# Router logits with the gate's columns as weights and the tokens moving, with a copy and a transpose behind them

### Which function is being tuned?

```python
mod = (silu(c) @ wmod).reshape(16, 6, 1, 1024)       # sa, ca, ga, sb, cb, gb; |ga|, |gb| floored at 0.25
h = layernorm(x) * (1 + ca) + sa
x = x + ga * (running mean over time of h)           # x: 16 x 2048 x 1024, fp32
h = layernorm(x) * (1 + cb) + sb
logits = h @ gate_w.T                                # 8 experts
probs = softmax(logits); weights, selected = top_k(probs, 2)
out = sum over the 2 selected e of weight[e] * (h @ expert_w[e].T + expert_b[e])
x = x + gb * out
```

### What does the change do?

In `logits` the two operands of the eight matmuls are swapped: the gate's 8 columns of a chunk are loaded, and the 128 tokens move, so that the result has 8 partitions and 128 elements. A new step of ScalarE, `logit_rows`, copies it from PSUM to SBUF; it stands between `copies(s-1)` and `expo(s-2)`. A new step of TensorE, `back`, transposes it to 128 partitions and 8 elements, where `pick` reads it; it stands between `cum(s+1)` and `flip(s)`.

```diff
+    lgT = sb("lgT", [E, 128])
+    pG = ps[6]
...
         def logits(i):
             s = i % 2
             pe.wait_ge(S["a_cp"], 2 * (i + 1))
             if i:
-                pe.wait_ge(S["v_sm"], 6 * (i - 1) + 2)
+                pe.wait_ge(S["a_lg"], i)
             for k in range(KC):
-                ins = mm(pL[:, 0:E], hT[:, s * D + k * 128: s * D + (k + 1) * 128],
-                         gateT[:, k * E:(k + 1) * E],
+                ins = mm(pG[0:E, 0:128], gateT[:, k * E:(k + 1) * E],
+                         hT[:, s * D + k * 128: s * D + (k + 1) * 128],
                          start=(k == 0), stop=(k == KC - 1))
             ins.then_inc(S["p_lg"], 1)
+
+        def back(i):
+
+            pe.wait_ge(S["a_lg"], i + 1)
+            if i:
+                pe.wait_ge(S["v_sm"], 6 * (i - 1) + 2)
+            tr(pL[:, 0:E], lgT[:, :], cst[0:E, C_IDN:C_IDN + E]).then_inc(S["p_bk"], 1)
...
             if s + 1 < NT:
                 cum(s + 1)
+            if 1 <= s <= NT:
+                back(s - 1)
             if s < NT:
                 flip(s)
...
         def pick(i):
-            ve.wait_ge(S["p_lg"], i + 1)
+            ve.wait_ge(S["p_bk"], i + 1)
...
+        def logit_rows(i):
+            ac.wait_ge(S["p_lg"], i + 1)
+            if i:
+                ac.wait_ge(S["p_bk"], i)
+            eng.copy(lgT[:, :], pG[0:E, 0:128]).then_inc(S["a_lg"], 1)
...
             if 1 <= s <= NT:
                 copies(s - 1)
+                logit_rows(s - 1)
             if s >= 2:
                 expo(s - 2)
             if 0 <= s < NT:
                 norm(s)
```

More of the change, by code:

```diff
@@ L152, in build_nc @@
     vf = vals.bitcast(F32)
-    names = ("p_mod p_tri p_lo p_tr p_lg p_rk p_rest p_T p_mA p_mB "
+    names = ("p_mod p_tri p_lo p_tr p_lg p_bk p_rk p_rest p_T p_mA p_mB "
              "v_pro v_st1 v_st2 v_rs v_xm v_mul v_ev v_sm v_gt v_pos v_sc v_G v_o "
-             "a_silu a_abs a_sq a_z a_ex a_cp a_hc a_t0 g_xb g_h1 "
+             "a_silu a_abs a_sq a_z a_ex a_cp a_lg a_hc a_t0 g_xb g_h1 "
              "d_const d_cc d_wm0 d_wm1 d_wm2 d_x0 d_x1 d_x2 d_xs0 d_xs1 d_hs0 d_hs1 d_hs2 "
```

### What does the profiler show before the change?

One profiled execution on the slowest core, in us unless ns is written; L12 is line 12 of the kernel. 1 busy time (PEld: TensorE's weight loads), 2 busy tenths in 40 slices (PEclk: granted clock), 3 DMA queues, 4 the chain that ended last, 5 costly groups with the idle time before them and its releaser, 6 DMA issues.

```text
span 1667.4 us, 14263 instructions; the slowest of 8 cores (1639.7 to 1667.4 us)
## 1 busy us (share of the span) xinstructions
PE 1465.2 (88%) x4120; PEld 723.8 (43%) x4120; DVE 708.3 (42%) x1416; ACT 323.3 (19%) x472; POOL 679.3 (41%) x558
## 2 busy tenths in 40 slices
PE   5895877777777549999999999999999999999996
PEld 2342444344444324444444444444444444444442
DVE  0105777877778523333332333332433232433332
ACT  0001333344434311111111111111111111111110
POOL 0002445555444334444434444434544434544441
PEclk9786677877777669999999999999999999999998
DMA  7679466755554113333264433355433355333334
GB/s 235 222 240 299 117 114 114 130 114 124 106 131 107 64 51 107 108 114 97 84 241 133 139 101 102 102 181 182 127 100 114 105 187 179 117 122 106 101 90 137
DMA packets 73149, 222.70 MB, mean 134 GB/s; under 512 B 31200, under 2 KB 31328, under 8 KB 68704
## 3 DMA queue, kind: packets, MB, share of 16 engines
q0 software_dynamic: 55440, 134.08, 25.1%
q1 hardware_dynamic: 15616, 65.17, 16.7%
q10 hardware_dynamic: 2016, 22.55, 4.0%
HBM read 462.72 MB, written 71.58 MB: 320 GB/s over the span
## 4 chain that ended last, share of the span: by engine, by line
PE 72%; DMA 7%; issue 7%; POOL 6%; DVE 5%; ACT 2%; ACTq 0%; DVEq 0%; POOLq 0%; SPq 0%
PE ps L261 55%; PE ps L215 6%; PE ps L178 5%; PE ps L241 4%; POOL h L649 4%; DMA wsl<-wmod 2%; DMA hG<-h1s,lt 2%; POOL slots L656 2%; PE ps L204 2%; PE ps L187 2%; ACT hT L551 2%; DMA xt<-x 1%; DMA out<-yb,lt 1%; DVE prod L393 1%; DVE st L333 1%
## 5 line engine op out<-in xcount | busy, mean ns | idle before, releaser
L261 PE MATMUL ps<-wsl,hT 128*128 128x512 f32 x2272 | 990.0, 594 | 3.0 <-DMA wsl<-WA,widx 1.9
L261 PEld LDWEIGHTS ps<-wsl,hT 128*128 128x128 f32 x2272 | 427.0, 191 | 515.1 <-issue 515.0
L482 DVE TENSOR_TENSOR yb<-ps,wsl 128x512 f32<-128x512 f32 x142 | 91.5, 686 | 579.3 <-PE ps L261 493.3
L587 ACT COPY hT<-ps 128x512 f32<-128x512 f32 x142 | 76.4, 589 | 838.8 <-PE ps L241 786.1
L696 POOL DMA_INDIRECT xr<-out,lt x71 | 74.4, 1048 | 349.5 <-DMA out<-yb,lt 349.2
L215 PE MATMUL ps<-gateT_s,hT 128*128 128x8 f32 x512 | 99.5, 332 | 63.3 <-ACT hT L551 56.2
L656 POOL DMA_INDIRECT slots<-vals,posI x64 | 69.5, 1085 | 208.2 <-DVE vals L402 198.0
L720 POOL DMA_INDIRECT wsl<-WB,widx x71 | 94.2, 1326 | 139.2 <-DVE yb L482 117.2
L643 POOL TENSOR_TENSOR xb<-xt,bbc 128x1024 f32<-128x1024 f32 x32 | 75.1, 2348 | 148.5 <-DMA xt<-x 121.5
L491 DVE TENSOR_TENSOR yb<-yb,xr 128x1024 f32<-128x1024 f32 x71 | 87.0, 1226 | 114.2 <-DMA xr<-out,lt 108.2
L178 PE MATMUL ps<-wsl,lhsC 128*128 128x512 f32 x192 | 105.8, 723 | 27.9 <-DMA vals<-vals 14.9
(11 more groups left out here) (80 smaller groups left out, 965.6 us busy)
## 6 DMA issues: line engine op xcount, KB each, us to landing
wsl<-wmod ACTq DMA_DIRECT2D x11, 1536.0 KB, 8.4
xt<-x SPq DMA_DIRECT2D x32, 512.0 KB, 8.3
out<-x SPq DMA_DIRECT2D x32, 512.0 KB, 7.7
h1s<-h SPq DMA_DIRECT2D x32, 512.0 KB, 7.3
wsl<-wmod SPq DMA_DIRECT2D x5, 1536.0 KB, 8.1
wsl<-WB SPq DMA_DIRECT2D x1, 2560.0 KB, 30.6
wsl<-WB ACTq DMA_DIRECT2D x1, 2560.0 KB, 22.6
wsl<-WA SPq DMA_DIRECT2D x1, 2048.0 KB, 23.9
```

Source lines behind the costliest of these rows:

```text
L261: ins = mm(pY[s][og][:, :], hT[:, s * D + k * 128: s * D + (k + 1) * 128], wsl[:, s * WS + k * D + og * 512: s * WS + k * D + og * 512 + 512],
L482: tt(yb[:, o:o + 512], pY[s][og][:, :], wsl[:, s * WS + 8 * D + og * 512: s * WS + 8 * D + og * 512 + 512], ALU.add).then_inc(sem, 1)
```

### How fast was the old version?

| what | value |
|---|---|
| time before, three runs | 1788.97 us median, 1658.29 to 1799.27 us |
| the profiled execution's own time | 1668.96 us |
| its span on the slowest core | 1667.4 us |
| spans of the 8 cores | 1639.7 to 1667.4 us |
| TensorE busy | 1465.2 us, 88% |
| VectorE busy | 708.3 us, 42% |
| GpSimd busy | 679.3 us, 41% |
| ScalarE busy | 323.3 us, 19% |
| TensorE weight loads | 723.8 us, 43% |

### What was predicted before the run?

The prediction took a ring of waits in the loop, with no engine full, as the bound; 2.0 us a tile x 31 tiles = 62 us, added to the median of 1788.97, gave 1851 us, range 1690 to 1875 us.

### What happened to the run time?

The edit cost 2.8% of the run time.

The changed kernel is slower: 1.028 times the time of the kernel before (95% interval 1.024 to 1.031). Its median is 1705.53 us (1697.25 to 1711.55, four runs); the kernel before, with one run added, has 1658.29, 1672.25, 1788.97 and 1799.27 us. Against the mean of 1658.29 and 1672.25, 1665.3 us, the median is 40 us longer, a ratio of 1.024 and so at the lower end of the interval, and the two profiled executions, from which the rows are taken, lie 43 us apart (1668.96 and 1711.55).

The account below looks back on a forecast made before the run.

Parts of the forecast that it names:

- sum of 62 us: In the loop over tiles: the predicted slowdown, 2.0 us a tile times 31 tiles.
- added to the median: Last step of the forecast: the 62 us put on the earlier kernel's median of 1788.97 us, giving 1851 us.
- both branches return to the logits: In the loop: later reciprocal (1.8 to 1.9 us) and later scaling (about 2.1 us) both delay the logits, 2.0 us a tile.
- the ring: Loop's cycle of waits, 13.65 us between logits starts: logits (3.55 us), rank, place, enlist, shift, flip, copies.
- Nothing gained: In the logits: swapped passes stream as many columns, 2048, so 3.3 to 3.6 us were expected against 3.55 us.
- The strongest way to no slowdown: In the logits: higher clock gives 2.16 instead of 3.55 us, returning 1.4 us a tile, near 1808 us; within 2%, chance 0.2.
- the table load: On ScalarE before the exponential: 1.28 us, formerly run during the logits, now expected after them and the new copy.
- The small transpose of the swapped result cost nothing: On TensorE in the loop: the added transpose stands where TensorE waits for shift, so no cost was expected.

### Why was the prediction right in its mechanism and wrong in its level and size?

The main cause of the measured outcome is the place of the new copy in ScalarE's list. Behind the copies of the transposed tile and ahead of the exponential and the norm, it makes these two, with the exponential's table load, wait for the end of the logits. That was forecast, and it is shown from both sides: the kernel before with nothing added but such a wait and a tiny copy took 1.029 times its time (1706.8 against 1658.1 us on the slowest core compared), and the changed kernel with its copy moved behind the norm took 0.989 (1639.3 us).

**The level: wrong.** The prediction added its sum of 62 us to the median of before, 1788.97 us, and gave 1851 us. The step that failed is "added to the median": the trace that it argued from was of an execution of 1668.96 us, a fourth run of before came out at 1672.25, and the changed kernel took 1705.53 us. Of the distance of 145 us, 124 are the difference between the median of before and 1665.3 us, the mean of its two shorter times (1658.29 and 1672.25), and no effect of the change. A sum read from one execution belongs on that execution's time: 1668.96 + 62 = 1731 us would have been 1.5% off. The stated range of 1690 to 1875 us holds the 1705.53 only because it was drawn over both levels of the kernel before; that is width, not insight.

**The size: 2.0 us a tile forecast, 1.45 measured.** Two delays were summed. VectorE's reciprocal, which reads the exponential's sum, was to come 1.8 to 1.9 us later behind the logits' end, and came 2.21 - 0.28 = 1.93 later; its scaling, which reads the norm, was to come 2.1 later, and came 3.35 - 1.20 = 2.15 later. Both were sized well. What failed is the step "both branches return to the logits", which took the full delay as a lengthening of the ring, the cycle of waits from one tile's logits to the next's. The prediction had that ring go from the transpose of the normed tile straight to its copies into SBUF. But in ScalarE's list a square root with a table load of its own stands before these copies, and it waits for VectorE's statistics, which follow VectorE's eviction. Before, the eviction waited 0.43 us a tile for the triangular sums of the running mean (mean of all cores); that slack stood behind the scaling and was used up first. In the mean of tiles 5 to 27 on all cores the period grew by 1.36 us: 1.93 at the reciprocal, 0.53 given back between the start of the transpose and the copies, 0.31 given back by shorter logits (3.21 to 2.90 us), and the other hand-overs together 0.27 longer. With the old operands and the wait alone, the scaling came 2.0 us later, the eviction's wait was gone as well, and the period grew by 1.66.

**"Nothing gained" by the swap: right for the logits at a given clock, wrong for the loop.** The swapped logits take 3.57 us at the lower clock against 3.55, and 1.91 at the higher against 1.92, as the count of columns said. But with the copy out of the way, at the end of ScalarE's list, the period fell from 13.15 to 12.57 us, 31 x 0.58 = 18 us, and the measured gain was 18.8 us. Over tiles 5 to 27 on cores 4 to 7 the period fell by 0.76 us: the copies started 0.50 us earlier behind the transpose, the logits 0.12 us earlier behind the copies, and the logits took 0.29 us less, as more of them ran at the higher clock; the reciprocal came 0.14 us later. The first and largest part comes from the triangular sums: their group of four passes took 3.5 us in the kernel before and 3.7 with the wait alone, where the weight loads of 128 columns stayed, and 2.1 to 2.3 us in all four kernels with 128 moving columns, so that VectorE's eviction had no longer to wait for them. The prediction had no term for the sums, since it only asked what the higher clock would do within the logits.

**The strongest way to no slowdown** was that moving columns bring the higher clock already within the logits, worth 1.4 us a tile. Part of that came: 99 of 256 groups of logits took under 2.6 us after the change, 79 before, and in tiles 5 to 28 alone 68 of 192 against 34, which makes most of the 0.31 us above. The larger effect lay one step later, in the triangular sums. There the later scaling gave part back: in the changed kernel TensorE idles 3.2 us a tile before the second sums of the running mean, and their group behind that idle time took 2.8 us against 2.4 before and 2.0 with the copy moved behind the norm.

**Of the 1.93 us at the reciprocal, the table load is the largest term.** With the table fetched ahead of the wait by an extra exponential that nobody reads, the reciprocal came 0.80 us behind the logits' end, 1.41 us earlier, and the kernel took 1.008 times the time of before. The Trainium skill, in "ScalarE: Activation LUTs", section "Step-by-step: what each stage is for", says that the compiler places a table load right before an activation whose function set isn't active; this trace agrees, with the load at 422.26 us, behind the copy's wait, and the exponential at 423.56.

**The small transpose of the swapped result cost nothing**, as said: the transpose of the normed tile, which follows it on TensorE, starts 0.16 us behind the end of GpSimd's addition in the changed kernel and 0.15 before, and with the copy moved and the small transpose in place the kernel was faster than before.

### What carries over to other kernels?

A step added to an engine that is 20% busy is not free if it waits: everything behind it in that engine's list waits too. Ask what stands behind the new wait, and put the step behind whatever doesn't need it, here behind the norm, which turned 1.028 times the time of before into 0.989. A table load counts as such a follower, since it isn't fetched until the engine comes to it; and a delay on one branch is to be cut by the waits that already stand on that branch, here 0.43 us of about 2. Add a predicted difference to the time of the execution from which it was read, not to a median of times that lie 8% apart.

### What did the runs show of the hardware?

- Identical fp32 groups of 4 passes of 512 columns took 1.96 us or 3.75 us, 16 passes of 128 columns 1.91 or 3.57 us, at the two levels of the granted clock (2.4 and 1.2 GHz). Sixteen passes with weight loads of 128 columns and 8 moving took the same, 1.92 and 3.55 us: whichever operand had the 128 columns, the group cost as much.
- The level of a group went with what TensorE did just before it. Behind sixteen passes with 8 moving columns the triangular sums ran at the lower one (mean 3.5 us the group; 1 of 256 groups under 2.6 us), behind sixteen passes with 128 moving columns, as long or shorter, mostly at the higher (2.3 us in the changed kernel; 226 of 256); the granted clock of a stretch of the loop was 0.66 with the wait and the old operands and 0.89 with the new operands and the copy out of the way. The Trainium skill, in "TensorE: Matmul & The Clock Gate", section "What's actually happening", puts it as "the default state is throttled, and activity releases the throttle"; the four kernels with moving tokens agree with that, and the two kernels with the old operands show that sixteen weight loads of 128 columns with 8 moving did not do as well.
- A switch of the activation table cost 1.28 us, and the exponential started 1.30 us after the load did (422.26 to 423.56). The Trainium skill, in "ScalarE: Activation LUTs", section "What ACT_TABLE_LOAD costs", has about 1.28 us for the load and 1.38 for a drain; the first agrees, and of the second these rows show nothing, so the measurement decides for 1.30.
- A copy from PSUM of 8 x 128 numbers took 0.25 us on ScalarE, against 0.58 us for 128 x 512.
